# Second-layer products of a graph network moved into the first layer, with half-size buffers for the rest

## Chip, cores and metric

The kernel runs on one core of a Trainium2 chip. The metric is the device time of one execution in microseconds (us); lower is better.

## What is computed

Two message-passing layers over one graph of N = 6250 nodes with 96 features and E = 200000 edges, sorted by destination. The reference, cut:

```python
h = relu(layernorm(x))
w = relu(edge_attr @ W1.T + b1) @ W2.T + b2          # per edge, 17 attributes
agg = segment_sum(w * h[src], dst)                   # first layer
x = x + relu(h @ Ws.T + bs + agg @ Wn.T + bn)
h = relu(layernorm(x))
out = segment_sum(h[src] @ W + b, dst)               # second layer
x = x + out / max(degree, 1)
```

## The kernel before

**First layer.** The edges are taken in 196 groups of 1024, from the last node downwards. For each group GpSimd issues eight indirect DMAs of 128 rows of h (L672, tile gat, four buffers), TensorE computes the edge weights (hidden, L901, tile hid_ps; edge_weights, L910, tile w_ps), VectorE compares the destinations into a one-hot matrix (L1186) and multiplies weights and rows into messages (L1393), and TensorE sums the messages by destination with the one-hot matrix (aggregate, L932, tile agg_ps). VectorE adds that to the sums acc0 in SBUF (add_sums, L1333). GpSimd runs a loop of its own; it waits for msg_done of the group four back, since four message buffers exist, and for the ids that SP loads. The other engines have the same loop over groups written out; each executes its list in order.

**Counts.** The second layer is linear in h, so the kernel doesn't gather a second time. It counts, for windows of 256 destination columns (a turn, 34 in all), how many edges go from each of 49 tiles of 128 source nodes to each column (hot_rows on VectorE, L1320 and L1322; count on TensorE, L923; evict on ScalarE, L779). Turns alternate between two stages in SBUF, stages[0] and stages[1]. When a turn closes (CLOSE[t]), keep writes its counts to counts_dram from ScalarE's queue.

**Products.** The second layer is then, for each turn, a product of the counts with the new h (parts1_rows, three bf16 parts), one matmul for each source tile and each half m of the columns (apply, L945, 291 columns wide). New h exists only once the sums of a block of 7 node tiles are final. The tables FINAL and UPDATE say at which group that is: block 6 at group 16, block 1 at group 124, block 0 after the last group. EARLY[t] is the number of tiles that are ready when turn t closes, from the top down: 0 for turns 0 to 4, 7 for turns 5 to 8, up to 42 for turns 28 to 33. These tiles are multiplied at once from the stage (early_apply), in group CLOSE[t] + 1 for m = 0 and CLOSE[t] + 2 for m = 1: one event. VectorE folds the three parts of each product (fold, L1291), builds a selection matrix (select_nodes, L1295 and L1298), TensorE moves the columns to their nodes (merge, L964) and VectorE adds them to acc1 (merge_add, L1308).

**The end.** Everything else, the list LATE of 39 pieces with 931 (turn, tile) pairs, comes after the last group: SP loads each piece from counts_dram (load_counts, L522) into one of RING = 4 buffers of up to 42 tiles, in turn: the part of acc0 whose sums are final after block 1's update (late0 on), stages[0], the arena, stages[1]. A buffer is loaded again when the piece four back is done (semaphore applied). TensorE's order there is piece r for m = 0, the merge of piece r − 1, piece r for m = 1 (late_apply, L945), over five banks of PSUM. The first two buffers are loaded within the layer, at groups 140 and 190 of SP's list. SP's list runs four groups ahead of the messages: first_ids(g) waits for the messages of group g − 4 (L535). At the same time the last block's new h is computed: VectorE adds products, stores x1 through SP (L516), waits for that store, centres (L1351) and so on; the folds of the first late piece stand behind that in VectorE's list. Last come seven products with w (L1084) and the output.

Of the kernel before, what the change touches and what calls it, by code (L numbers as in the profile page):

```python
# [29 lines left out]
Q = 7  # L30
# [28 lines left out]
MID = 4  # L59

# [61 lines left out]
def ready_tiles(t):  # L122
# [13 lines left out]
assert all(UPDATE[k] not in (CLOSE[t] + 3, CLOSE[t] + 2) for k in UPDATE for t in EVENT)  # L136
assert all(hi - lo <= MOST for _, lo, hi in LATE)

# [11 lines left out]
def parts_wait(t):  # L150

    return DVE_STEPS * (EARLY[t] // Q)


def gnn_program(nc, x, src_ids, src_cols, dst_ids, dst_flat, edge_flat, w1b, w2t, b2, wst, bs, wnt, bn, w, b, out):
# [12 lines left out]
    with ExitStack() as ctx:  # L168
# [105 lines left out]
        ring = [tiles16(acc_rows[0][:, late0:late0 + ARENA], MOST), stages[0], tiles16(arena, MOST), stages[1]]  # L274
# [32 lines left out]
        def early_jobs(t):  # L307

            return 2 * sum(e <= t for e in EVENT)

# [80 lines left out]
        counts_out = [sem(f"counts_out{u}") for u in range(2)]  # L391
        counts_in = [sem(f"counts_in{j}") for j in range(RING)]

# [52 lines left out]
        def _(sp):  # L446
# [100 lines left out]
            for g in range(GROUPS):  # L547
# [319 lines left out]
        def _(pe):  # L867
# [106 lines left out]
            for g in range(GROUPS):  # L974
# [14 lines left out]
                for t in EVENT:  # L989
                    if g == CLOSE[t] + 3:  # L990
                        merge(EVENT[t], 0)
# [8 lines left out]
                for t in EVENT:  # L1000
                    for m in range(CHUNKS):
                        if g == CLOSE[t] + 1 + m:
                            early_apply(t, m)

            def late_apply(r, m):
                t, lo, hi = LATE[r]
                job = 2 * (EVENTS + r) + m
# [4 lines left out]
                pe.wait_ge(folded, max(2 * EVENTS, job - len(banks) + 1))  # L1012
# [7 lines left out]
            for t in EVENT:  # L1020
                if CLOSE[t] + 3 >= GROUPS:
                    merge(EVENT[t], 0)
            for r in range(len(LATE)):
                late_apply(r, 0)
                if r > 0:
                    merge(EVENTS + r - 1, 1 + (r - 1) % 2)
                late_apply(r, 1)
            merge(EVENTS + len(LATE) - 1, 1 + (len(LATE) - 1) % 2)
# [3 lines left out]
            with pe.If(wide > 0):  # L1032
                pe.wait_ge(merge_added, 2 * (EVENTS + len(LATE)))
# [58 lines left out]
        def _(dve):  # L1092
# [287 lines left out]
            for g in range(GROUPS + 1):  # L1380
# [13 lines left out]
                if g > 0:  # L1394

                    dve.wait_ge(agg_done, g)
                    for t in EVENT:
                        if g == CLOSE[t] + 4:
                            dve.wait_ge(merged, EVENT[t] + 1)
                            merge_add(EVENT[t], t)  # L1400
# [7 lines left out]
                for t in EVENT:  # L1408
                    if g == CLOSE[t] + 2:
                        fold(2 * EVENT[t], 0, banks[0])  # L1410
# [174 lines left out]
```

## Time and profile before

| | |
|---|---|
| three runs, median (lowest, highest) | 2377.69 us (2373.88, 2380.24) |
| profiled execution, time | 2373.72 us |
| its span, first to last instruction | 2371.2 us |
| TensorE busy, matmul | 1952.3 us (82%) |
| VectorE busy | 1602.3 us (68%) |
| ScalarE busy | 924.1 us (39%) |
| GpSimd busy | 1534.5 us (65%) |
| TensorE's mean granted clock | 0.880 of full speed |

The profile is of one execution. Busy shares are averages over stages with different limits, so the stages have to be read apart: the first layer up to about 2062 us, the late products from about 2075 to 2340, then the output. Indirect DMAs count as busy on GpSimd while it issues them. The gap of 2.5 us between time and span lies outside the instructions.

### The profile page before, as it was taken

How to read it: one execution, taken by the hardware profiler on the slowest of the kernel's cores; microseconds unless marked ns; L12 is line 12 of the kernel's file. 1: busy time of each engine (PE TensorE's matmuls, PEld its weight loads, DVE VectorE, ACT ScalarE, POOL GpSimd, SP SyncE). 2: the span in 40 equal slices, each digit the busy share in tenths (PEclk: the TensorE clock that was granted, in tenths of full speed). 3: DMA queues.
4: the chain of work that ended last, by engine and by line, in shares of the span. 5: the costliest groups of instructions: out<-in, count | busy, mean ns of one | idle time of the engine just before them, and what ended most of it. 6: DMA issues, size and time to landing. Idle time of an engine off the chain costs nothing.

```text
span 2371.2 us, 43496 instructions
## 1 busy us (share of the span) xinstructions
PE 1952.3 (82%) x13811; PEld 1454.8 (61%) x13812; DVE 1602.3 (68%) x4874; ACT 924.1 (39%) x1562; POOL 1534.5 (65%) x1615
## 2 busy tenths in 40 slices
PE   1558978898989888888888887878786787799997
PEld 1445545565666666666666665666565565677776
DVE  7679877787787778667767777666665777432245
ACT  1115766565565555545543333333332333200001
POOL 4766777777777777777777777777777777500000
PEclk9668999999889999988988887898787787899997
DMA  4334555535343433333333334232323324276553
GB/s 118 90 105 137 181 184 168 169 109 164 109 135 107 147 104 93 95 102 100 86 92 90 94 83 130 65 84 72 75 73 69 80 63 129 81 299 231 202 171 88
DMA packets 172429, 283.08 MB, mean 119 GB/s; under 512 B 88695, under 2 KB 128935, under 8 KB 165722
## 3 DMA queue, kind: packets, MB, share of 16 engines
q1 hardware_dynamic: 117308, 142.47, 18.8%
q0 software_dynamic: 50016, 76.92, 14.9%
q10 hardware_dynamic: 4896, 61.02, 6.6%
q8 instruction: 117, 1.92, 0.3%
q14 instruction: 92, 0.75, 0.1%
HBM read 187.93 MB, written 92.34 MB: 118 GB/s over the span
## 4 chain that ended last, share of the span: by engine, by line
POOL 48%; issue 18%; PE 16%; DVE 8%; DMA 4%; POOLq 1%; SPq 1%; DVEq 0%; ACT 0%; ACTq 0%
POOL gat L672 48%; PE count_ps L945 3%; PE apply_ps L945 3%; PE hid_ps L945 3%; DMA gat<-node_table,idx 2%; PE w_ps L910 2%; PE count_ps L923 2%; DVE h_all L1320 1%; DVE arena L1393 1%; PE agg_ps L932 1%; PE agg_ps L964 1%; DVE h_all L1322 1%; PE count_ps L1084 1%; PE hid_ps L901 0%; DMA x_dram<-xb 0%
## 5 line engine op out<-in xcount | busy, mean ns | idle before, releaser
L672 POOL DMA_INDIRECT gat<-node_table,idx x1563 | 1505.5, 963 | 490.5 <-issue 470.2
L779 ACT ACTIVATE stage_words<-count_ps 128x490 f32 (+6 forms) x1208 | 658.4, 545 | 892.9 <-PE count_ps L923 785.1
L910 PE MATMUL w_ps<-w2t_sb,arena 97*128 97x96 f32 x3136 | 511.1, 318 | 335.8 <-DVE arena L1393 329.3
L910 PEld LDWEIGHTS w_ps<-w2t_sb,arena 97*128 97x128 f32 x3136 | 484.0, 231 | 401.7 <-DVE arena L1393 373.3
L1320 DVE TENSOR_SCALAR h_all<-iota,num_now 128x490 f16<-128x490 f16 (+6 forms) x1568 | 620.8, 396 | 90.4 <-PE count_ps L923 82.2
L923 PE MATMUL count_ps<-h_all 128*128 128x490 f16 (+6 forms) x2416 | 591.8, 352 | 17.8 <-ACT stage_words L779 9.7
L1322 DVE TENSOR_SCALAR h_all<-iota,num_now 128x256 f16<-128x256 f16 (+1 forms) x1568 | 446.1, 285 | 0.0
L1393 DVE TENSOR_TENSOR arena<-w_ps,gat 128x768 f32<-128x768 f32 x196 | 186.8, 953 | 307.2 <-DMA gat<-node_table,idx 303.2
L923 PEld LDWEIGHTS count_ps<-h_all 128*128 128x128 f16 x2416 | 230.4, 111 | 220.0 <-issue 109.0
L932 PEld LDWEIGHTS agg_ps<-hot,arena 128*96 128x96 f32 x3136 | 326.4, 180 | 21.1 <-issue 8.1
L932 PE MATMUL agg_ps<-hot,arena 128*96 128x96 f32 x3136 | 329.7, 263 | 0.0
L719 ACT ACTIVATE arena<-hid_ps 96x1024 f32<-96x1024 f32 x196 | 199.3, 1017 | 126.1 <-PE hid_ps L901 119.8
L945 PE MATMUL apply_ps<-parts_rows,stage_words 128*128 128x291 bf16 x1652 | 218.2, 287 | 0.0
L901 PE MATMUL hid_ps<-arena 54*96 54x512 bf16 x1176 | 201.3, 456 | 0.0
L1186 DVE TENSOR_TENSOR hot<-w_ps,rel 128x768 f32<-128x768 f32 x196 | 185.7, 948 | 10.8 <-PE w_ps L910 10.6
L945 PEld LDWEIGHTS apply_ps<-parts_rows,stage_words 128*128 128x128 f16 x1652 | 160.5, 97 | 51.5
L901 PEld LDWEIGHTS hid_ps<-arena 54*96 54x96 bf16 x1176 | 64.3, 135 | 97.1 <-issue 83.7
L859 ACT ACTIVATE stage_words<-acc 97x896 f32<-97x896 f32 x7 | 6.5, 947 | 259.6 <-DVEq L1532 248.8
L1291 DVE TENSOR_REDUCE merge_rows<-apply_ps 128x97 f32<-128x291 f32 x58 | 26.6, 459 | 93.0 <-PE apply_ps L945 93.0
L1308 DVE TENSOR_TENSOR acc<-acc,agg_ps 97x128 f32 (+1 forms) x136 | 45.8, 337 | 31.6 <-issue 17.6
L1333 DVE TENSOR_TENSOR acc<-acc,agg_ps 96x96 f32 x196 | 47.6, 243 | 18.7 <-PE agg_ps L932 17.4
L945 PE MATMUL hid_ps<-parts_rows,stage_words 128*128 128x291 bf16 x406 | 53.4, 287 | 0.0
(168 smaller groups left out, 1044.3 us busy)
## 6 DMA issues: line engine op xcount, KB each, us to landing
gat<-node_table,idx POOLq DMA_INDIRECT x1563
edge_parts<-arena SPq DMA_DIRECT2D x196, 108.0 KB
arena<-edge_parts SPq DMA_DIRECT2D x392, 54.0 KB
counts_dram<-stage_words ACTq DMA_DIRECT2D x5, 3136.0 KB
arena<-edge_flat SPq DMA_DIRECT2D x49, 288.0 KB
counts_dram<-stage_words ACTq DMA_DIRECT2D x5, 2240.0 KB
counts_dram<-stage_words ACTq DMA_DIRECT2D x4, 2688.0 KB
stage_words<-counts_dram SPq DMA_DIRECT2D x4, 2688.0 KB, 11.1
```

Of the source, the lines that this page charges most:

```text
L672: pool.indirect_dma_start(gat[s][:, j, :], None, table[0], bass.IndirectOffsetOnAxis(ap=idx[s][:, j:j + 1], axis=0)).then_inc(gat_in[s], 16)
L719: nc.scalar.activation(hid[0:D, :], hid_ps[0:D, :], ACT.Relu).then_inc(relu_done, 1)
L779: nc.scalar.activation(stages[t % 2][:, :, bass.ds(at_column + part * x.nodes, x.nodes)], count_ps[fill % BANKS][:, 0:x.keys].rearrange("p ...
L901: last = nc.tensor.matmul(hid_ps[0:D, half * HALF:(half + 1) * HALF], w1_rows[rows, k, :], ea[s][rows, :], start=(k == 0), stop=(k == K3 - 1))
L910: last = nc.tensor.matmul(w_ps[:, j, 0:D], hid[:, j * P:(j + 1) * P], w2t_sb[:, :], start=True, stop=True)
L923: last = nc.tensor.matmul(count_ps[fill % BANKS][:, 0:x.keys].rearrange("p (q r) -> p q r", q=Q), low_hot(v, tile, part * P, (part + 1) * ...
L932: last = nc.tensor.matmul(agg_ps[0:D, 0:W], msg[g % 2][:, j, :], hot32[g % 2][:, j, :], start=(j == 0), stop=(j == J - 1))
L945: last = nc.tensor.matmul(bank, counts[:, tile - lo, m * P:(m + 1) * P], parts1_rows[:, tile, 0:R * D1], start=(tile == lo), stop=(tile == ...
L1186: nc.vector.tensor_tensor(to, iota_ps.unsqueeze(1).to_broadcast(shape), rel[:, g, :].unsqueeze(2).unsqueeze(3).to_broadcast(shape), ALU.is ...
L1320: nc.vector.tensor_scalar(key_hot(v, tile, x), iota16[:, 0:x.keys].rearrange("p (q r) -> p q r", q=Q), now[:, 0, j:j + 1], None, ALU.is_equal)
L1322: last = nc.vector.tensor_scalar(low_hot(v, tile, 0, x.parts * P), iota16[:, 0:x.parts * P], now[:, 1, j:j + 1], None, ALU.is_equal)
L1393: nc.vector.tensor_tensor(msg[g % 2], w_ps[:, :, 0:D], gat[s], ALU.mult).then_inc(msg_done, 1)
```

## The change

The table of events gets 19 more. The five turns 0 to 4 and then turns 5 to 18 have 21 more tiles each multiplied within the first layer, once block 1 is ready, in the slots that no old event takes: the first in group 133, the last in group 180, two groups for each. Their counts aren't in a stage any more; SP loads them again from counts_dram (load_again), into two halves of the part of acc0 that is free by then, in its group slot + 2, which is two groups ahead of the product since its list runs four ahead. A reload waits until the product two reloads back is done. Folds, selection, merge and add are those of every event; a fold now also waits for the merge of the event before.

LATE then holds 532 pairs, again in 39 pieces: 14 of 21 tiles, 9 of 14, 16 of 7, in the order 5 of 21, 5 of 7, 4 of 21, 5 of 14, 5 of 7, 5 of 21, 4 of 14, 6 of 7. The four buffers are halved into eight. The first four are loaded at group 192 of SP's list, two after the last group, and two after its products.

```diff
+AGAIN = 19
...
-EVENT = {t: n for n, t in enumerate(t for t in range(TURNS) if EARLY[t])}
-EVENTS = len(EVENT)
-LATE = [(t, Q, TILES) for t in range(TURNS) if not EARLY[t]] + [(t, 0, TILES - EARLY[t]) for t in range(TURNS) if EARLY[t]] \
-    + [(t, 0, Q) for t in range(TURNS) if not EARLY[t]]
-RING = 4
+class Event:
+    def __init__(self, turn, lo, hi, slot, again=None):
+        self.turn, self.lo, self.hi, self.slot, self.again = turn, lo, hi, slot, again
+HALF_TILES = 21
+LEFT = [(t, TILES - EARLY[t] - n * HALF_TILES) for n in range(2) for t in range(TURNS) if TILES - EARLY[t] - (n + 1) * HALF_TILES >= Q]
+EVENTS = [Event(t, TILES - EARLY[t], TILES, CLOSE[t] + 1) for t in range(TURNS) if EARLY[t]]
+TAKEN = {e.slot + m for e in EVENTS for m in range(CHUNKS)}
+AT = READY[1] + 1
+for n in range(AGAIN):
+    while AT in TAKEN or AT + 1 in TAKEN:
+        AT += 1
+    t, hi = LEFT[n]
+    EVENTS.append(Event(t, hi - HALF_TILES, hi, AT, n))
+    AT += CHUNKS
+EVENTS.sort(key=lambda e: e.slot)
+AGAINS = [e for e in EVENTS if e.again is not None]
+JOBS = CHUNKS * len(EVENTS)
+REST = [min(e.lo for e in EVENTS if e.turn == t) if any(e.turn == t for e in EVENTS) else TILES for t in range(TURNS)]
+LATE = []
+for t, hi in LEFT[AGAIN:]:
+    LATE.append((t, hi - HALF_TILES, hi))
+    REST[t] = hi - HALF_TILES
+LATE += [(t, 0, REST[t]) for t in range(TURNS)]
+RING = 8
...
-        ring = [tiles16(acc_rows[0][:, late0:late0 + ARENA], MOST), stages[0], tiles16(arena, MOST), stages[1]]
+        halves = [tiles16(acc_rows[0][:, late0 + u * ARENA // 2:late0 + (u + 1) * ARENA // 2], HALF_TILES) for u in range(2)]
+        ring = [*[stages[0][:, u * HALF_TILES:(u + 1) * HALF_TILES, :] for u in range(2)], *halves,
+                *[tiles16(arena[:, u * ARENA // 2:(u + 1) * ARENA // 2], HALF_TILES) for u in range(2)],
+                *[stages[1][:, u * HALF_TILES:(u + 1) * HALF_TILES, :] for u in range(2)]]
...
+            def load_again(e):
+
+                if e.again > 1:
+                    sp.wait_ge(applied, CHUNKS * (EVENTS.index(AGAINS[e.again - 2]) + 1))
+                else:
+                    sp.wait_ge(dve_up, (BLOCKS - 2) * DVE_STEPS + 2)
+                sp.wait_ge(counts_out[e.turn % 2], 16 * (e.turn // 2 + 1))
+                sp.dma_start(halves[e.again % 2].rearrange("p t n -> p (t n)"),
+                             counts_dram[e.turn, :, e.lo * CW:e.hi * CW]).then_inc(again_in[e.again % 2], 16)
...
-                if g == UPDATE[1] + 16:
-                    sp.wait_ge(dve_up, 5 * DVE_STEPS + 2)
-                    load_counts(0)
-                if g == GROUPS - 6:
+                for e in AGAINS:
+                    if g == e.slot + 2:
+                        load_again(e)
+                if g == GROUPS - 4:
                     stage_done_with(0)
-                    load_counts(1)
+                    for r in range(4):
+                        if r == 2:
+                            sp.wait_ge(applied, CHUNKS * (EVENTS.index(AGAINS[-1]) + 1))
+                        load_counts(r)
...
-            load_counts(2)
+            for r in range(4, 6):
+                load_counts(r)
             stage_done_with(1)
-            load_counts(3)
+            for r in range(6, RING):
+                load_counts(r)
             store_block(BLOCKS - 1, ORDER[-1])
             for r in range(RING, len(LATE)):
-                sp.wait_ge(applied, 2 * (EVENTS + r - RING + 1))
+                sp.wait_ge(applied, JOBS + CHUNKS * (r - RING + 1))
                 load_counts(r)
-                if r == RING + 1:
+                if r == RING + 3:
...
-            def early_apply(t, m):
-                job = 2 * EVENT[t] + m
-                pe.wait_ge(count_copied, fills_through(END[t] - 1))
-                pe.wait_ge(dve_up, parts_wait(t))
+            def early_apply(n, e, m):
+                job = CHUNKS * n + m
+                if e.again is None:
+                    pe.wait_ge(count_copied, fills_through(END[e.turn] - 1))
+                    counts = stages[e.turn % 2][:, e.lo:e.hi, :]
+                else:
+                    pe.wait_ge(again_in[e.again % 2], 16 * (e.again // 2 + 1))
+                    counts = halves[e.again % 2]
+                pe.wait_ge(dve_up, parts_wait(e.lo))
                 if job > 0:
                     pe.wait_ge(folded, job)
-                lo = TILES - EARLY[t]
-                apply(job, banks[0], stages[t % 2][:, lo:TILES, :], (lo, TILES), m)
+                apply(job, banks[0], counts, (e.lo, e.hi), m)
...
-                        if g == CLOSE[t] + 1 + m:
-                            early_apply(t, m)
+                        if g == e.slot + m:
+                            early_apply(n, e, m)
...
-                for t in EVENT:
-                    if g == CLOSE[t] + 2:
-                        fold(2 * EVENT[t], 0, banks[0])
-                        select_nodes(EVENT[t], t, 0)
-                    if g == CLOSE[t] + 3:
-                        fold(2 * EVENT[t] + 1, 0, banks[0])
+                for n, e in enumerate(EVENTS):
+                    if g == e.slot + 1:
+                        if n > 0:
+                            dve.wait_ge(merged, n)
+                        fold(CHUNKS * n, 0, banks[0])
+                        select_nodes(n, e.turn, 0)
+                    if g == e.slot + 2:
+                        fold(CHUNKS * n + 1, 0, banks[0])
```

TensorE, group 150 of the first layer. w_ps are the edge weights, count_ps the counts, hid_ps the hidden layer, agg_ps the aggregate. Before:

```order
L910 MATMUL w_ps<-w2t_sb,arena 128x96 x4
L923 MATMUL count_ps<-h_all 128x392 x2
L910 MATMUL w_ps<-w2t_sb,arena 128x96 x4
L923 MATMUL count_ps<-h_all 128x392 x2
L901 MATMUL hid_ps<-arena 96x512 x6
L923 MATMUL count_ps<-h_all 128x392 x2
L932 MATMUL agg_ps<-hot_0,arena 96x96 x8
L923 MATMUL count_ps<-h_all 128x392 x2
```

The same group with the change:

```order
L959 MATMUL w_ps<-w2t_sb,arena 128x96 x4
L972 MATMUL count_ps<-h_all 128x392 x2
L959 MATMUL w_ps<-w2t_sb,arena 128x96 x4
L972 MATMUL count_ps<-h_all 128x392 x2
L950 MATMUL hid_ps<-arena 96x512 x6
L972 MATMUL count_ps<-h_all 128x392 x2
L1017 MATMUL agg_ps<-merge_rows 97x128
L1017 MATMUL agg_ps<-merge_rows 97x224
L981 MATMUL agg_ps<-hot_0,arena 96x96 x8
L972 MATMUL count_ps<-h_all 128x392 x2
L994 MATMUL apply_ps<-parts_rows,acc 128x291 x21
```

A product of 21 tiles out of the free part of acc0 stands at the group's end, and the merge of the event before it in front of the aggregate.

SP, its loads from the last group on, L522 (L556 with the change) a piece of counts, L516 (L550) the store of x1. Before:

```order
L535 DMA idx<-src_ids 128x8
L545 DMA arena<-edge_parts 54x512 x2
...
L522 DMA arena<-counts_dram 128x10752
L522 DMA stage_words<-counts_dram 128x10752
L516 DMA x_dram<-xb 128x672
L522 DMA acc<-counts_dram 128x10752
L522 DMA stage_words<-counts_dram 128x10752
L590 DMA h_all<-x_dram 128x4704
```

With the change:

```order
L579 DMA idx<-src_ids 128x8
L589 DMA arena<-edge_parts 54x512 x2
L556 DMA arena<-counts_dram 128x5376
L556 DMA arena<-counts_dram 128x1792
L556 DMA stage_words<-counts_dram 128x1792 x2
L550 DMA x_dram<-xb 128x672
L556 DMA stage_words<-counts_dram 128x1792 x2
L556 DMA acc<-counts_dram 128x5376 x2
L639 DMA h_all<-x_dram 128x4704
```

Ahead of the store stand 21 + 7 + 7 + 7 tiles of counts instead of 42 + 42.

## Rows read from the trace of the kernel before

**Rows 1.** The page's costliest groups: count, busy us, mean ns, idle before.

```profile
L672 POOL DMA_INDIRECT gat<-node_table,idx x1563 | 1505.5, 963 | 490.5 <-issue 470.2
...
L1320 DVE TENSOR_SCALAR h_all<-iota,num_now 128x490 f16<-128x490 f16 (+6 forms) x1568 | 620.8, 396 | 90.4 <-PE count_ps L923 82.2
```

**Rows 2.** GpSimd's gathers, 1000 to 2070 us, and its idle time before them.

```profile
L672 POOL DMA_INDIRECT gat<-node_table,idx x841: 940/944/1751, 1000.3 to 2061.0; - x169
...
  DVE arena L1393: 1.5, 5
```

**Rows 3.** Busy time by stretch; clock, DMA share and GB/s last.

```profile
800.00:1000.00 200.00, 178.12 (x1337) 129.52 (x1336) 148.14 (x456) 110.27 (x195) 151.81 (x159) 0.94 0.38 104
...
1400.00:1600.00 200.00, 166.50 (x1182) 126.04 (x1180) 139.95 (x437) 71.51 (x116) 151.54 (x160) 0.86 0.35 89
1600.00:1800.00 200.00, 159.16 (x1096) 123.67 (x1096) 128.18 (x424) 64.12 (x110) 151.56 (x160) 0.81 0.31 75
...
2100.00:2200.00 100.00, 100.00 (x794) 77.85 (x793) 20.84 (x67) 0.00 (x0) 0.00 (x0) 1.00 0.67 263
```

**Rows 4.** TensorE's timeline in the layer: start us, us, instruction, [idle before].

```profile
1561.42 5.42 PE L945 MATMUL apply_ps<-parts_rows,stage_words 128*128 128x291 bf16 x42
...
1571.84 5.42 PE L945 MATMUL apply_ps<-parts_rows,stage_words 128*128 128x291 bf16 x42
...
1591.82 1.13 PE L910 MATMUL w_ps<-w2t_sb,arena 97*128 97x96 f32 x8 [2.06 <-DVE arena L1393]
...
1601.78 2.02 PE L910 MATMUL w_ps<-w2t_sb,arena 97*128 97x96 f32 x8 [4.53 <-DVE arena L1393]
```

**Rows 5.** TensorE's timeline, first late product, its first merge, and the last merge.

```profile
2075.45 5.42 PE L945 MATMUL apply_ps<-parts_rows,acc 128*128 128x291 bf16 x42
...
2092.00 0.84 PE L964 MATMUL agg_ps<-hot 128*97 128x128 f32 x4 [0.62 <-DVE hot L1298]
...
2338.59 0.81 PE L964 MATMUL agg_ps<-hot 128*97 128x128 f32 x4 [1.19 <-DVE hot L1291]
```

**Rows 6.** SP's timeline: a reload is issued when a piece is done.

```profile
2284.06 0.32 SPq L522 DMA_DIRECT2D arena<-counts_dram  x1
2289.91 0.32 SPq L522 DMA_DIRECT2D stage_words<-counts_dram  x1
2294.01 0.32 SPq L522 DMA_DIRECT2D acc<-counts_dram  x1
...
2308.66 0.32 SPq L522 DMA_DIRECT2D acc<-counts_dram  x1
2311.54 0.32 SPq L522 DMA_DIRECT2D stage_words<-counts_dram  x1
```

**Rows 7.** VectorE's timeline, centring of the last block.

```profile
2086.82 0.86 DVE L1351 TENSOR_TENSOR xb<-xb,stat 128x672 f32<-128x672 f32 x1 [7.38 <-DMA x_dram<-xb]
```

**Rows 8.** DMA issues, 2060 to 2340 us: count, size, median us to landing.

```profile
stage_words<-counts_dram SPq DMA_DIRECT2D x3, 1344.0 KB, 5.8
...
stage_words<-counts_dram SPq DMA_DIRECT2D x5, 448.0 KB, 3.3
```

**Rows 9.** Waits, 1400 to 1900 us: us in total, times, longest.

```profile
DVE arena L1393 <- DMA gat<-node_table,idx: 104.6, 39, 5.0
```

**Rows 10.** Timeline around the reload within the layer.

```profile
1462.52 0.35 SPq L522 DMA_DIRECT2D acc<-counts_dram  x1
...
1473.85 0.96 DVE L1393 TENSOR_TENSOR arena<-w_ps,gat 128x768 f32<-128x768 f32 x1 [5.04 <-DMA gat<-node_table,idx]
```

**Rows 11.** Timeline, a slow gather and the gather beside an event's selection.

```profile
1504.95 0.74 DVE L1127 TENSOR_TENSOR arena<-arena 128x576 f32<-128x576 f32 x1
1505.19 1.32 POOL L672 DMA_INDIRECT gat<-node_table,idx  x1 [0.30 <-issue]
...
1643.15 0.53 DVE L1298 TENSOR_SCALAR merge_rows<-iota,node_now 128x128 f32<-128x128 f16 x2
...
1643.28 0.97 POOL L672 DMA_INDIRECT gat<-node_table,idx  x1 [0.30 <-issue]
```

More of the change, by code:

```diff
@@ L135 @@
 assert all(x.units <= P - NEAR[1][0] and x.keys <= HALF and x.window <= FRONT for x in SECTIONS)
-assert all(UPDATE[k] not in (CLOSE[t] + 3, CLOSE[t] + 2) for k in UPDATE for t in EVENT)
-assert all(hi - lo <= MOST for _, lo, hi in LATE)
+assert all(UPDATE[k] not in (e.slot + 1, e.slot + 2) for k in UPDATE for e in EVENTS)
+assert all(0 < hi - lo <= HALF_TILES for _, lo, hi in LATE) and AT < GROUPS - 4
+assert all(b.slot >= a.slot + CHUNKS for a, b in zip(EVENTS, EVENTS[1:]))
+assert all(sum(hi - lo for u, lo, hi in [*LATE, *((e.turn, e.lo, e.hi) for e in EVENTS)] if u == t) == TILES for t in range(TURNS))
 def fills_through(c):
@@ L307, in early_jobs @@
         def early_jobs(t):
-            return 2 * sum(e <= t for e in EVENT)
+            return CHUNKS * max([n + 1 for n, e in enumerate(EVENTS) if e.again is None and e.turn <= t], default=0)
         r_x1 = stage_words[0]
@@ L391, in gnn_program @@
         counts_out = [sem(f"counts_out{u}") for u in range(2)]
+        again_in = [sem(f"again_in{u}") for u in range(2)]
         counts_in = [sem(f"counts_in{j}") for j in range(RING)]
@@ L1019, in _ @@
             update_products(w_ps, ORDER[-1], 0, Q).then_inc(products_done, 1)
-            for t in EVENT:
-                if CLOSE[t] + 3 >= GROUPS:
-                    merge(EVENT[t], 0)
+            for n, e in enumerate(EVENTS):
+                if e.slot + 2 >= GROUPS:
+                    merge(n, 0)
             for r in range(len(LATE)):
@@ L1025, in _ @@
                 if r > 0:
-                    merge(EVENTS + r - 1, 1 + (r - 1) % 2)
+                    merge(len(EVENTS) + r - 1, 1 + (r - 1) % 2)
                 late_apply(r, 1)
-            merge(EVENTS + len(LATE) - 1, 1 + (len(LATE) - 1) % 2)
+            merge(len(EVENTS) + len(LATE) - 1, 1 + (len(LATE) - 1) % 2)
             pe.wait_ge(bad_ready, 1)
@@ L1396, in _ @@
                     dve.wait_ge(agg_done, g)
[L1397 to L1400, printed above, removed]
+                    for n, e in enumerate(EVENTS):
+                        if g == e.slot + 3:
+                            dve.wait_ge(merged, n + 1)
+                            merge_add(n, e.turn)
                     for n, k in enumerate(ORDER[:-1]):
@@ L1407, in _ @@
                     add_sums(g - 1).then_inc(added, 1)
-                for t in EVENT:
-                    if g == CLOSE[t] + 2:
-                        fold(2 * EVENT[t], 0, banks[0])
-                        select_nodes(EVENT[t], t, 0)
-                    if g == CLOSE[t] + 3:
-                        fold(2 * EVENT[t] + 1, 0, banks[0])
+                for n, e in enumerate(EVENTS):
+                    if g == e.slot + 1:
[3 more added lines that the diff above has]
+                        select_nodes(n, e.turn, 0)
+                    if g == e.slot + 2:
+                        fold(CHUNKS * n + 1, 0, banks[0])
                 for n, k in enumerate(ORDER[:-1]):
@@ L1446, in _ @@
             features(n)
-            for t in EVENT:
-                if CLOSE[t] + 4 > GROUPS:
-                    dve.wait_ge(merged, EVENT[t] + 1)
-                    merge_add(EVENT[t], t)
+            for n, e in enumerate(EVENTS):
+                if e.slot + 3 > GROUPS:
+                    dve.wait_ge(merged, n + 1)
+                    merge_add(n, e.turn)
+            n = BLOCKS - 1
             centers(n)
             variances(n)
-            fold(2 * EVENTS, 1, banks[0])
+            fold(JOBS, 1, banks[0])
             normals(n)
-            fold(2 * EVENTS + 1, 1, banks[1])
-            select_nodes(EVENTS, LATE[0][0], 1)
+            fold(JOBS + 1, 1, banks[1])
+            select_nodes(len(EVENTS), LATE[0][0], 1)
             rests(n, k)
@@ L1459, in _ @@
             for r in range(len(LATE)):
-                event, u = EVENTS + r, 1 + r % 2
+                event, u = len(EVENTS) + r, 1 + r % 2
                 if r > 0:
```

20 lines of the change are left out of this document (10 added, 10 removed).

## The prediction

> **What bounds the kernel now.** I read the busy table first. GpSimd issues 1563 indirect gathers of 963 ns, and the idle time in front of them is all "issue", about 0.3 us each [rows 1]. From 1000 us on its own row shows 841 gathers between 1000.3 and 2061.0: (2061.0 − 1000.3)/840 = 1.263 us per gather, 8 per group of 1024 edges, so 10.1 us per group. Only 1.5 us of that stretch went to waiting for VectorE, in five waits [rows 2]. So the first layer runs at the pace of the gathers and ends when the last of them ends, near 2062 us; nothing that fits beside them costs time.
>
> Second, the stretches. Behind the gathers TensorE is busy 166.5 of 200 us at 1400 to 1600 and 159.2 at 1600 to 1800, at granted clocks of 0.86 and 0.81, against 178.1 at 0.94 between 800 and 1000, where GpSimd still issued 159 gathers. From 2100 on TensorE is 100% busy at 1.00 and GpSimd does nothing [rows 3]. That end is TensorE's alone.
>
> Third, TensorE's timeline in the layer. A slot that carries a product of 42 tiles takes 1571.84 − 1561.42 = 10.42 us from product to product, of which the product is 42 × 0.125 = 5.25, so the rest of a group is 5.17 us. A group without a product then waits: w_ps at 1601.78 had stood idle 4.53 us for the messages and then ran at half speed (2.02 us for 8 matmuls instead of 1.13); after an idle time of 2.06 us, at 1591.82, it ran at full speed [rows 4]. So a slot without a product has 10.1 − 5.2 = 4.9 us free at full clock.
>
> Fourth, the end. It goes from 2075.45 (first late product) to the last merge at 2338.59: 263.1 us [rows 5]. SP issues a reload each time a piece is done, so the distance between its rows is the price of a piece: 5.85 us for 21 tiles, 4.10 for 14, 2.88 for 7, where VectorE's fold and select set the pace and not 14 × 0.125 = 1.75 [rows 6].
>
> **The change, part by part.**
> *The end.* Before: 39 pieces with 931 tiles. After: again 39 pieces, with 532 tiles: 14 of 21, 9 of 14 and 16 of 7. By the steps above that is 14 × 5.85 + 9 × 4.10 + 16 × 2.88 = 81.9 + 36.9 + 46.1 = 164.9 us. Before, in the same manner (14 tiles more are 14 × 2 × 0.125 = 3.5 us, so 11.11 for 42, 9.35 for 35 and 7.60 for 28): 9 × 11.11 + 5 × 9.35 + 5 × 7.60 + 5 × 5.85 + 4 × 4.10 + 11 × 2.88 = 262.1, which with 0.6 us of stall is what the trace has. The products removed, 399 × 2 × 0.125 = 99.8 us, are thus worth 97.2, since five of the new 7-tile pieces pay the VectorE floor.
>
> *The stall at its start.* TensorE can do three products before it needs VectorE's first fold; that fold stands behind the centring of the last block, which waited 7.38 us for the store of x1, queued behind loads of counts [rows 7]. The first merge of a late piece came at 2092.00 after 0.62 us idle [rows 5]. After, three products of 21 tiles end at 2075.45 + 7.9 = 2083.3 instead of 2091.4. The loads in front of the store are 42 tiles instead of 84: 1344 KB took 5.8 us and 448 KB 3.3 [rows 8], for 21 + 7 + 7 + 7 tiles some 10 to 12 us from 2068 on when they overlap, so the store lands near 2080.5 and the merge, 5.2 us behind the centring as before, comes at 2085.7. The stall is 2.4 us: 1.8 more than now. At the ends: nothing more than now, or the store as late as now (merge at 2092.0, stall 8.7, 8.1 more).
>
> *Feeding the end.* One piece in three needs 1344 KB within 5.85 us, the rest need less, and the other seven buffers hold at least 7 × 2.88 = 20 us of work against landing times of 3.3 to 5.8 us [rows 8]. I take no wait. After the first eight pieces 406 tiles remain to be loaded; at the 21-tile load's rate (64 KB × 406/1344 × 5.8 = 112 us, and 2352 KB for x1, 10 us more) they fit in the 165.
>
> *Products in the layer.* 19 events of two products of 21 tiles fill 38 slots between groups 133 and 181, which with the five old events of 42 tiles there leaves hardly one free. Each slot gets 2.63 us and every second one a merge of 0.6: 5.2 + 2.6 + 0.3 = 8.1 us against 10.1. An old slot takes 10.4 and the next ones win that back. Cost 0, and since idle falls to about 2 us, [rows 4] say that the clock stays up. The cover is the gather pace; without it they would cost 38 × 2.63 + 19 × 0.6 = 111 us.
>
> *VectorE in the layer.* Each event adds two folds of 0.46, a copy of 0.16, selects of 0.53, and two adds with their issue (about 1.5): 3.1 us in two groups. VectorE waits for the gather in 39 of some 48 groups of 1400 to 1900, 104.6 us, 2.2 per group [rows 9], against 3.1 × 19/49 = 1.2 per group added. Cost 0. The new wait of a fold for the merge before it is on a merge that stands a group earlier on TensorE.
>
> *SP and the reloads.* A reload waits for the product two events back, which ends 8 us after its group's messages; the ids and edge loads queued behind it on SP wait for the next group's messages anyway, 10 us after. The gathers run with four message buffers, nearly 30 us ahead. On the DMA engines: the one reload of this kind now (2688 KB, issued 1462.52) made the messages wait 5.04 us, to 1473.85 [rows 10]; no wait of GpSimd followed [rows 2]. Nineteen of half that size, one per 20 us, delay one group in two by up to 5 us, inside that lead. Cost 0 to GpSimd, bounds 0 and 19 × 5.8 (below).
>
> *Gathers slowed by VectorE.* The slow gathers that I looked up stand beside VectorE's operations on two SBUF operands: 1.32 us at 1505.19 next to L1127. Next to an event's selects (1643.15) the gather took 0.97 instead of 0.94 [rows 11]. Nineteen more events: 19 × 0.03 × 2, about 1 us.
>
> **Sum.** 2373.7 (the profiled execution, span 2371.2) − 97.2 + 1.8 + 1 = 2279.3. That execution is 4.0 us below the median of the three runs, 2377.7, so against the median 2283.3; I say 2283. A measurement tells about 0.3% or 7 us.
>
> **The rivals.**
> *GpSimd locked out by the added VectorE work.* In this kernel it would be: each event's copy and two selects hold the gathers for their whole time, 19 × (0.16 + 0.53) = 13 us, giving 2296. For it: VectorE does slow some gathers. Against it: the 0.97 us in [rows 11], and the 1568 operations of L1320, a tensor_scalar too and 8 in every group, beside gathers whose median is 0.944 [rows 1, 2]. The Trainium skill (SBUF — State Buffer, Who interferes with whom) says that a VectorE copy or tensor_scalar that enters a mode using both ports takes the pair shared with GpSimd exclusively, and the other side fully blocks. By that rule the sum would be the 2296. Chance 0.05.
>
> *The layer becomes TensorE's or VectorE's.* With every slot filled there is 2 us of slack per group; reload contention, half-clock spells after a late gather (0.9 us for each eight matmuls of w_ps) and the old 42-tile slots could eat it. If the 49 groups took 11 us, the lag would be 49 × 0.9 = 44 us less the lead of 27: 17 us, so 2300. Against: 800 to 1000 us, where the load was the same and nothing was lost. Chance 0.09.
>
> *Slower than before: the reload stops the gathers.* If a reload's packets kept GpSimd's descriptors from being taken, each would cost GpSimd its landing time: 19 × 5.8 = 110 us, giving 2393. It decides above 95.4/19 = 5.0 us per reload. Against: [rows 2, 10], a load of twice the size and no stop of GpSimd. Chance 0.03.
>
> *The change does less than it says*, the end being fed too slowly: then up to 10 us of waits in it, 2293. Chance 0.03.
>
> **How the numbers follow.** Forecast 0.80, lockout 0.05, lag 0.09, slower 0.03, fed too slowly 0.03. The forecast's own spread is the stall (−2 to +6) and the runs' spread (−4 to +3): 2276 to 2292. Taking in the lockout and the slow feed makes it 2275 to 2298; the lag's upper part and the slower case stay out. Faster by over 0.3%: 0.96; within: 0.01; slower: 0.03.
>
> **What would show it.** Right: last gather still near 2062 us and GpSimd at 159 to 160 gathers per 200 us between 1400 and 1900; TensorE's granted clock there above 0.9; late products from about 2075 to about 2243; pieces of 5.85, 4.10 and 2.88 us; one stall of 2 to 3 us at the first late merge. Wrong: gathers that wait for VectorE, a last gather behind 2070, or TensorE waiting for counts loads in the end.

## The result and the profile after

The changed kernel takes 2276.05 us, median of four runs (2275.58 to 2278.73), against 2376.43 of the kernel before measured beside it (2373.88 to 2380.24): a ratio of 0.9579, 95% interval 0.9562 to 0.9595, 100.4 us less. The profiled execution took 2275.58 us; its span is 2273.4, which is 97.8 less than the span before.

The page's costliest group of the kernel after, columns as in [rows 1]:

```profile
L721 POOL DMA_INDIRECT gat<-node_table,idx x1563 | 1505.2, 963 | 491.5 <-issue 470.9
```

Its gathers on GpSimd, 1000 to 2070 us: shortest, median and longest in ns, start of the first and the last, then the idle time before them put down to VectorE (us, times):

```profile
L721 POOL DMA_INDIRECT gat<-node_table,idx x843: 940/945/1533, 999.5 to 2062.1; - x169
...
  DVE arena L1446: 0.9, 3
```

Against [rows 1, 2] hardly anything moved: 963 ns each as before, the last at 2062.1 instead of 2061.0, three waits for VectorE instead of five. The first layer still runs at the pace of the gathers, and 19 more events lie beside them.

The stretches after, columns as in [rows 3]:

```profile
800.00:1000.00 200.00, 180.19 (x1348) 129.14 (x1346) 150.19 (x464) 112.19 (x198) 152.16 (x158) 0.95 0.39 104
1400.00:1600.00 200.00, 179.98 (x1363) 138.37 (x1361) 148.50 (x470) 68.77 (x111) 151.56 (x160) 0.92 0.42 116
1600.00:1800.00 200.00, 182.77 (x1477) 143.11 (x1476) 143.17 (x481) 64.21 (x111) 151.55 (x160) 0.96 0.47 136
2100.00:2200.00 100.00, 97.44 (x749) 74.91 (x747) 50.90 (x168) 0.00 (x0) 0.00 (x0) 1.00 0.66 250
```

Between 1400 and 1800 TensorE is busy 37.1 us longer than before, VectorE 23.5 us, GpSimd the same: taken as one stretch, it holds 319 gathers in both. TensorE's granted clock rose from 0.86 and 0.81 to 0.92 and 0.96. At the higher clock the old work takes less time too, so the busy time grew by less than the added work: between 1600 and 1800 there are 381 more matmuls for 23.6 us.

TensorE's timeline after, three filled slots, then the start and the end of the late products:

```profile
1601.20 2.79 PE L994 MATMUL apply_ps<-parts_rows,acc 128*128 128x291 bf16 x21
1605.45 1.13 PE L959 MATMUL w_ps<-w2t_sb,arena 97*128 97x96 f32 x8 [1.45 <-DVE arena L1446]
...
1610.72 2.79 PE L994 MATMUL apply_ps<-parts_rows,acc 128*128 128x291 bf16 x21
1613.49 1.13 PE L959 MATMUL w_ps<-w2t_sb,arena 97*128 97x96 f32 x8
...
1617.11 0.76 PE L1017 MATMUL agg_ps<-merge_rows 128*97 128x128 f32 x4
...
1619.36 2.79 PE L994 MATMUL apply_ps<-parts_rows,acc 128*128 128x291 bf16 x21
...
2060.49 5.42 PE L994 MATMUL apply_ps<-parts_rows,stage_words 128*128 128x291 bf16 x42
...
2074.62 2.79 PE L994 MATMUL apply_ps<-parts_rows,stage_words 128*128 128x291 bf16 x21
2077.25 5.41 PE L994 MATMUL hid_ps<-parts_rows,stage_words 128*128 128x291 bf16 x42
2084.38 0.84 PE L1017 MATMUL agg_ps<-hot 128*97 128x128 f32 x4 [1.72 <-DVE hot L1351]
...
2090.32 0.76 PE L1017 MATMUL agg_ps<-hot 128*97 128x128 f32 x4
...
2096.16 0.76 PE L1017 MATMUL agg_ps<-hot 128*97 128x128 f32 x4
...
2240.60 0.81 PE L1017 MATMUL agg_ps<-hot 128*97 128x128 f32 x4 [1.20 <-DVE hot L1344]
```

A filled slot goes 8.6 to 9.5 us from product to product (1601.20, 1610.72, 1619.36) and waits 0 to 1.5 us for messages, where an empty one waited 4.53 and fell to half clock [rows 4]. The end runs from 2074.62 to 2240.60: 166.0 us instead of 263.1 [rows 5], with a piece of 21 tiles 5.84 us from merge to merge, as in [rows 6].

Before, the product of 42 tiles that stands at 2060.49 above took longer, at a mean granted clock of 0.86 instead of 1.00:

```profile
2060.57 6.29 PE L945 MATMUL apply_ps<-parts_rows,stage_words 128*128 128x291 bf16 x42
```

VectorE's timeline after, the last add of the layer and the centring of the last block:

```profile
2078.90 0.39 DVE L1361 TENSOR_TENSOR acc<-acc,agg_ps 97x224 f32 x1 [0.50 <-DVE acc L1361]
2079.20 0.85 DVE L1404 TENSOR_TENSOR xb<-xb,stat 128x672 f32<-128x672 f32 x1
```

The waits after, 1400 to 1900 us, columns as in [rows 9]:

```profile
DVE arena L1446 <- DMA gat<-node_table,idx: 84.3, 37, 4.1
```

The centring has no wait in front of it, against 7.38 us for the store in [rows 7]. VectorE still waits for gathers in 37 groups, 20.3 us less than in [rows 9]: it had room.

### The profile page after: what moved, and what is told of

It is laid out like the page before. It is cut to its first block, busy times and chain, and to the rows that moved or that the text cites. A ratio compares the mean times of both kernels' runs of the same rounds, so it can differ in the third digit from the quotient of the medians.

```text
span 2273.4 us, 44052 instructions
## 1 busy us (share of the span) xinstructions
PE 1913.4 (84%) x13887; PEld 1426.1 (63%) x13888; DVE 1636.0 (72%) x5007; ACT 925.8 (41%) x1562; POOL 1534.2 (67%) x1615
## 4 chain that ended last, share of the span: by engine, by line
POOL 54%; issue 20%; PE 13%; DVE 7%; DMA 1%; POOLq 1%; DVEq 0%; ACT 0%; ACTq 0%
POOL gat L721 54%; PE apply_ps L994 3%; PE count_ps L994 2%; PE hid_ps L994 2%; PE w_ps L959 2%; PE count_ps L972 1%; PE agg_ps L981 1%; DMA gat<-node_table,idx 1%; PE agg_ps L1017 1%; DVE arena L1446 1%; PE hid_ps L950 1%; DVE h_all L1373 1%; PE count_ps L1137 1%; DVE hot L1344 1%; DVE acc L1361 0%
## 5 line engine op out<-in xcount | busy, mean ns | idle before, releaser
L959 PE MATMUL w_ps<-w2t_sb,arena 97*128 97x96 f32 x3136 | 485.2, 306 | 274.1 <-DVE arena L1446 267.7
L959 PEld LDWEIGHTS w_ps<-w2t_sb,arena 97*128 97x128 f32 x3136 | 458.3, 220 | 337.7 <-DVE arena L1446 309.9
L972 PE MATMUL count_ps<-h_all 128*128 128x490 f16 (+6 forms) x2416 | 580.0, 347 | 18.3 <-ACT stage_words L828 11.2
L981 PEld LDWEIGHTS agg_ps<-hot,arena 128*96 128x96 f32 x3136 | 316.1, 175 | 21.2 <-issue 8.2
L981 PE MATMUL agg_ps<-hot,arena 128*96 128x96 f32 x3136 | 319.9, 258 | 0.0
L994 PE MATMUL apply_ps<-parts_rows,stage_words 128*128 128x291 bf16 x1582 | 208.6, 287 | 0.0
L1239 DVE TENSOR_TENSOR hot<-w_ps,rel 128x768 f32<-128x768 f32 x196 | 185.9, 949 | 11.5 <-PE w_ps L959 11.4
L950 PE MATMUL hid_ps<-arena 54*96 54x512 bf16 x1176 | 193.6, 441 | 0.0
L994 PE MATMUL apply_ps<-parts_rows,acc 128*128 128x291 bf16 x868 | 115.4, 287 | 0.0
L1344 DVE TENSOR_REDUCE merge_rows<-apply_ps 128x97 f32<-128x291 f32 x96 | 43.8, 456 | 83.7 <-PE apply_ps L994 82.7
L994 PEld LDWEIGHTS apply_ps<-parts_rows,acc 128*128 128x128 f16 x868 | 84.1, 97 | 25.5
L1361 DVE TENSOR_TENSOR acc<-acc,agg_ps 97x128 f32 (+1 forms) x174 | 58.6, 337 | 38.1 <-issue 17.9
```

What stands on the lines that cost most here:

```text
L950: last = nc.tensor.matmul(hid_ps[0:D, half * HALF:(half + 1) * HALF], w1_rows[rows, k, :], ea[s][rows, :], start=(k == 0), stop=(k == K3 - 1))
L959: last = nc.tensor.matmul(w_ps[:, j, 0:D], hid[:, j * P:(j + 1) * P], w2t_sb[:, :], start=True, stop=True)
L972: last = nc.tensor.matmul(count_ps[fill % BANKS][:, 0:x.keys].rearrange("p (q r) -> p q r", q=Q), low_hot(v, tile, part * P, (part + 1) * ...
L981: last = nc.tensor.matmul(agg_ps[0:D, 0:W], msg[g % 2][:, j, :], hot32[g % 2][:, j, :], start=(j == 0), stop=(j == J - 1))
L994: last = nc.tensor.matmul(bank, counts[:, tile - lo, m * P:(m + 1) * P], parts1_rows[:, tile, 0:R * D1], start=(tile == lo), stop=(tile == ...
L1239: nc.vector.tensor_tensor(to, iota_ps.unsqueeze(1).to_broadcast(shape), rel[:, g, :].unsqueeze(2).unsqueeze(3).to_broadcast(shape), ALU.is ...
```

## The experiments

Each ran beside the kernel before, whose median there was 2375.85 us (e1, e3, e4, e5), 2375.14 (e2, e6, e7, e8) and 2380.87 (e9, e10, e11). Ratios are medians against that neighbour, with the 95% interval. The columns "last gather" (its start) and "rest" (span minus that) split each profiled execution where the gathers end.

| kernel | median us | ratio (interval) | last gather | rest |
|---|---|---|---|---|
| before | 2376.43 | 1 | 2061.0 | 310.2 |
| the change | 2276.05 | 0.9579 (0.9562–0.9595) | 2062.1 | 211.3 |
| e1 halves only | 2397.38 | 1.0094 (1.0077–1.0111) | 2062.6 | 331.1 |
| e8 halves only, store first | 2389.42 | 1.0058 (1.0041–1.0074) | 2065.9 | 322.0 |
| e2 10 products | 2343.13 | 0.9864 (0.9847–0.9880) | 2068.1 | 274.0 |
| e3 products twice | 2282.73 | 0.9612 (0.9596–0.9628) | 2066.0 | 211.2 |
| e4 reloads twice | 2279.23 | 0.9604 (0.9587–0.9622) | 2064.0 | 212.5 |
| e5 four buffers | 2276.76 | 0.9590 (0.9574–0.9606) | 2060.4 | 212.5 |
| e6 22 products | 2266.40 | 0.9550 (0.9531–0.9569) | 2060.5 | 199.8 |
| e7 24 products | 2260.42 | 0.9515 (0.9499–0.9531) | 2065.7 | 193.6 |
| e9 the change, store first | 2282.06 | 0.9588 (0.9575–0.9601) | 2069.1 | 211.2 |
| e10 22 products, store first | 2266.90 | 0.9528 (0.9515–0.9541) | 2064.2 | 198.4 |
| e11 e7 once more | 2263.18 | 0.9500 (0.9487–0.9512) | 2070.1 | 191.3 |

### What does each half of the change do alone?

**e1, halves only.**

```diff
-AGAIN = 19
+AGAIN = 0
...
-                            sp.wait_ge(applied, CHUNKS * (EVENTS.index(AGAINS[-1]) + 1))
+                            sp.wait_ge(dve_up, (BLOCKS - 2) * DVE_STEPS + 2)
```

> No product is moved into the layer (the count of added events is 0), the end has the eight half buffers and 58 pieces: 33 of 21 tiles, 9 of 14, 16 of 7. Theory (the gain is TensorE work taken out of the end and hidden under the gathers): the end lasts 33 x 5.85 + 9 x 4.10 + 16 x 2.88 = 276 us instead of 263, so 12 to 14 us slower than before. Rival (the finer buffers bring part of the gain): not slower than before, or faster.

Slower than before by 21.5 us, more than the 12 to 14 expected. The timeline of e1, VectorE's row and TensorE's:

```profile
2087.12 0.86 DVE L1404 TENSOR_TENSOR xb<-xb,stat 128x672 f32<-128x672 f32 x1 [7.99 <-DMA x_dram<-xb]
...
2092.31 1.49 PE L1017 MATMUL agg_ps<-hot 128*97 128x128 f32 x4 [9.12 <-DVE hot L1351]
2093.59 3.56 PE L994 MATMUL count_ps<-parts_rows,stage_words 128*128 128x291 bf16 x21
```

The sum for the pieces held: from the first late product (2075.15) to the last merge (2361.05), less the stall, it is 276.8 us, where 276 were expected. The surplus stands here. All four loads in front of the store of x1 are of 21 tiles, 84 in all as before, so the centring is as late as before, but three products of 21 tiles cover 7.9 us of it and not 15.8. The stall is 9.12 us, the merge behind it runs at half clock (1.49 us instead of 0.76), and the product behind that at a mean of 0.77 (3.56 us instead of 2.79).

**e8, the same with the store first.**

```diff
             sp.wait_ge(agg_done, GROUPS)
+            store_block(BLOCKS - 1, ORDER[-1])
             for r in range(4, 6):
...
-            store_block(BLOCKS - 1, ORDER[-1])
```

> The kernel with no product moved and eight half buffers, which stalled 9.1 us at the first late merge, with one edit: SP issues the store of the last block's x1 ahead of the loads of the fifth to eighth piece. Theory (the stall is the store queued behind 84 tiles of loads): TensorE's idle time before the first late merge falls from 9.1 to 1.7 to 2.5 us, and the time by 7 us. Rival (the stall has another cause, such as the fold's place behind the last block's steps): still 9 us.

8.0 us less than e1. TensorE's timeline of e8:

```profile
2087.89 0.84 PE L1017 MATMUL agg_ps<-hot 128*97 128x128 f32 x4 [1.43 <-DVE hot L1351]
```

The stall is 1.43 us; so e1's was the store's place in its queue. The loads of the fifth to eighth piece now leave behind the store, and nothing waits for them. What is left is the price of halving itself, 322.0 − 310.2 = 11.8 us. From the first late product (2078.41) to the last merge (2355.24), less the stall, it is 275.4 us against 262.5 before, 12.9 more. Most of that is not VectorE's floor. There are 58 pieces instead of 39, and each has a merge of its own: 5.85 us for a piece of 21 tiles less two products of 2.63 is 0.59, and 19 × 0.59 = 11.2 us. The floor, 2.88 − 2 × 0.875 − 0.59 = 0.54 us for a piece of 7 tiles, comes in for only five more pieces, 2.7 us. The two together are an estimate of 13.9.

**e2, ten products.** Only `AGAIN = 10`.

> The change with 10 products of 21 tiles moved instead of 19; the late list has 48 pieces, 23 of 21 tiles. Theory (each moved event takes 5.85 us out of the end and costs the layer nothing): the end lasts 217.5 us plus the stall; the first pieces are 21 tiles, so 84 tiles lie ahead of the store and the stall is 9 us instead of 2: 9 x 5.85 + 7 = 60 us slower than the change, 2336. Rival (moved work is partly paid in the layer, so half of it gives more than half): clearly below 2330.

67 us slower than the change where 60 were expected; the rival's bound of 2330 is excluded. Behind the last gather it is 62.7 us. The stall is 8.00 us (the centring waited 6.52 for the store: 84 tiles ahead of it again), and the last gather came at 2068.1, 6 us behind that of the change. Whether the edit is to blame for that is answered by e9.

### What hides the work in the layer?

**e3, each of the 19 products computed twice** (the second result overwrites the first).

```diff
+                if e.again is not None:
+                    for tile in range(e.lo, e.hi):
+                        nc.tensor.matmul(banks[0], counts[:, tile - e.lo, m * P:(m + 1) * P], parts1_rows[:, tile, 0:R * D1],
+                                         start=(tile == e.lo), stop=(tile == e.hi - 1))
                 apply(job, banks[0], counts, (e.lo, e.hi), m)
```

> The change, with every one of the 38 added products in the layer done twice into the same bank (the second pass starts the sum anew). Theory (a slot has 4.9 us free and the gathers run some 27 us ahead): a slot takes 5.2 + 5.25 + 0.3 = 10.7 us against 10.1, over 49 groups 30 us of lag, of which the lead takes nearly all: 0 to 8 us slower than the change. Rival (the slots have no room beyond what the change uses): 38 x 2.63 = 100 us slower than the change.

Its stretches, columns as above:

```profile
1400.00:1600.00 200.00, 191.08 (x1505) 149.17 (x1506) 142.04 (x450) 66.75 (x107) 151.85 (x159) 0.95 0.41 112
1600.00:1800.00 200.00, 200.00 (x1691) 160.17 (x1689) 134.50 (x453) 60.69 (x103) 151.40 (x160) 1.00 0.46 130
```

38 more products of 2.63 us, 100 us of TensorE, fill it between 1600 and 1800 completely at full clock, and GpSimd still issues 160 gathers. The rest behind the last gather is that of the change to 0.1 us. The median is 6.7 us above the change, within the 0 to 8 expected.

Part of that is the edit's own. GpSimd's waits in e3 from 1000 us on (us in total, times, longest), and its longest wait in the timeline:

```profile
POOL gat L721 <- DMA idx<-src_ids: 7.4, 7, 4.2
...
1824.55 0.94 POOL L721 DMA_INDIRECT gat<-node_table,idx  x1 [4.24 <-DMA idx<-src_ids]
```

The change has no wait for ids there. In e3 SP waited 13.2 us for the product two reloads back, issued its reload at 1815.84, and the ids stood behind that in its list, at 1816.23. Beyond the 0.3 us that stand before every gather GpSimd's waits for ids are 5.3 us, enough for the delay of the last gather against the change (3.9 us). So GpSimd's lead was used up near 1824 us: a second set of 38 products, 100 us of TensorE, still fits but for some 5 us.

**e4, each reload done twice**, the second after the first has landed. TensorE waits for both, in an edit left out here.

```diff
-                sp.dma_start(halves[e.again % 2].rearrange("p t n -> p (t n)"),
-                             counts_dram[e.turn, :, e.lo * CW:e.hi * CW]).then_inc(again_in[e.again % 2], 16)
+                for copy in range(2):
+                    sp.dma_start(halves[e.again % 2].rearrange("p t n -> p (t n)"),
+                                 counts_dram[e.turn, :, e.lo * CW:e.hi * CW]).then_inc(again_in[e.again % 2], 16)
+                    sp.wait_ge(again_in[e.again % 2], 16 * (2 * (e.again // 2) + copy + 1))
```

> The change, with every one of the 19 reloads in the layer done twice, one after the other, SP waiting for each to land. Theory (reloads only delay messages, inside the lead): within 3 us of the change, GpSimd's gathers still at 1.26 us each. Rival (a reload costs the layer its landing time, hidden in the change only because there is one): 19 x 6 = 114 us slower, or any part of it.

Its stretches:

```profile
1400.00:1600.00 200.00, 181.66 (x1394) 141.32 (x1393) 148.26 (x470) 70.69 (x114) 151.31 (x160) 0.91 0.53 159
1600.00:1800.00 200.00, 175.41 (x1444) 141.11 (x1442) 140.08 (x471) 62.12 (x107) 151.76 (x159) 0.93 0.59 180
```

They move 43 and 44 GB/s more than those of the change and hold 160 and 159 gathers. A reload that stopped GpSimd would have cost 110 us here; the median is 3 us above. Eight gathers waited for ids, 3.4 us in all, which is 1.0 beyond the usual 0.3 each.

**e5, four buffers of 21 tiles instead of eight.**

The ring, which is the main edit (the loads within and behind the layer are cut to match):

```diff
-RING = 8
+RING = 4
...
+        ring = [stages[0][:, 0:HALF_TILES, :], halves[0], tiles16(arena[:, 0:ARENA // 2], HALF_TILES), stages[1][:, 0:HALF_TILES, :]]
```

> The change with its list of late pieces, but four buffers of 21 tiles instead of eight. Theory (the end is TensorE's, the loads have room): 0 to 4 us slower than the change, the waits at the places where pieces of 21 tiles follow pieces of 7. Rival (eight buffers are what keeps the end fed): 15 us slower or more.

No difference (0.9590 against 0.9579, the intervals overlap), and no wait for counts in the end; the stall is 2.33 us. Eight buffers bring nothing that the halving itself doesn't: they are there because a product of 21 tiles needs only half a buffer.

### What is left, and is the layer full?

**e6, 22 products.** Only `AGAIN = 22`.

> The change with 22 products moved, up to group 187; the late list has 36 pieces, two of 21 tiles ahead of those that need the last block. Theory (slots up to the layer's end are as free as the others): 3 x 5.85 = 17.6 us faster than the change, 2258 to 2260. Rival (the last groups are needed as they are, the lag meets the loads for the end): less than 10 us.

A miss: 2258 to 2260 us were expected, and 2266.40 came. The medians of the change and of e6 are 9.6 us apart, where the rival said less than 10, and the intervals of the two ratios overlap. Behind the last gather the profiled execution is 11.5 us shorter, not 17.6. The pieces gave 16.4 (147.9 us from the first late product to the last merge less the stall, against 164.3). Three other terms took back 4.9: the stall 1.8, the wait at the end 2.1, and 1.1 at the start, as the first late product came 13.6 us behind the last gather instead of 12.5. The timeline of e6, VectorE's row and TensorE's:

```profile
2080.43 0.86 DVE L1404 TENSOR_TENSOR xb<-xb,stat 128x672 f32<-128x672 f32 x1 [1.58 <-DMA x_dram<-xb]
...
2085.61 0.84 PE L1017 MATMUL agg_ps<-hot 128*97 128x128 f32 x4 [3.50 <-DVE hot L1351]
```

The store is waited for again, 1.58 us. The wait behind the last merge for ScalarE is 6.23 us instead of 4.18 (6.28 in e10, 3.98 in e7); its cause stays open.

**e7, 24 products.** Three remainders of 21 tiles are split into 14 and 7, so that three pieces need no rows of block 0, and the loads into the reload buffers come after SP's loop.

```diff
+AGAIN = 24
...
+for t in (19, 20, 21):
+    LATE.append((t, Q, REST[t]))
+    REST[t] = Q
...
-                    for r in range(4):
-                        if r == 2:
-                            sp.wait_ge(applied, CHUNKS * (EVENTS.index(AGAINS[-1]) + 1))
+                    for r in range(2):
                         load_counts(r)
...
             sp.wait_ge(agg_done, GROUPS)
+            sp.wait_ge(applied, CHUNKS * (EVENTS.index(AGAINS[-1]) + 1))
+            for r in range(2, 4):
+                load_counts(r)
```

> 24 products moved, up to group 191, the last free slots of two groups before the last event. Three pieces of 14 tiles, cut from turns 19 to 21, stand first in the late list, since every other piece needs the last block; the loads into the two reload buffers stand after SP's last group. 37 pieces: 6 of 21, 12 of 14, 19 of 7. Theory: 6 x 5.85 + 12 x 4.10 + 19 x 2.88 = 139.0 us for the end instead of 164.9, and the stall grows by 2.8 us, since three products of 14 tiles end earlier: 23 us faster than the change, 2253. Rival: loads late in the layer delay the last messages, and the stall is bigger: 2260 or more.

17.7 us less than the change behind the last gather, where 23 were expected; the median, 2260.42, is 7 above the forecast of 2253 and just at the rival's 2260. TensorE's timeline of e7:

```profile
2059.99 3.73 PE L963 MATMUL w_ps<-w2t_sb,arena 97*128 97x96 f32 x16 [4.53 <-DVE arena L1450]
2063.52 2.77 PE L985 MATMUL agg_ps<-hot,arena 128*96 128x96 f32 x16
2066.08 6.46 PE L998 MATMUL apply_ps<-parts_rows,stage_words 128*128 128x291 bf16 x42
...
2090.52 1.49 PE L1021 MATMUL agg_ps<-hot 128*97 128x128 f32 x4 [3.99 <-DVE hot L1355]
```

The w_ps of the last group waited 4.53 us for VectorE's messages, and what follows ran at a granted clock of 0.50 (16 matmuls of agg_ps in 2.77 us instead of 1.52) and then 0.83 (the product of 42 tiles in 6.46 instead of 5.42). So the first late product came 15.4 us behind the last gather and not 12.5. The pieces took 141.5 us instead of 139.0. The stall of 3.99 us is not the store's: three products of 14 tiles are 5.3 us, and VectorE's chain lets the first late merge start 9.4 us behind the first late product (2081.12).

**e9, the change with the store first**, edit as in e8.

> The changed kernel with the store of x1 ahead of the loads of the fifth to eighth piece. In the changed kernel the centring of the last block (2079.20) did not wait for the store any more, and the stall of 1.72 us is VectorE's own chain. Theory: then nothing is left to gain, the stall stays at 1.4 to 1.8 us and the ratio is that of the change, 0.956 to 0.960 (2272 to 2280 us). Rival, that the 42 tiles of loads still hold up the store: the stall falls below 1 us and the time by 2 us or more.

The stall is 1.80 us, the ratio that of the change: nothing was left to gain. The median, 2282.06, is above the 2272 to 2280 expected. And it shows something else. GpSimd's view of e9, 1000 to 2070 us:

```profile
L721 POOL DMA_INDIRECT gat<-node_table,idx x844: 941/947/1572, 1000.0 to 2069.1; - x169
```

Up to the last group e9 has the instructions of the change, and its last gather came 7.0 us later: (2069.1 − 1000.0)/843 = 1.268 us per gather against (2062.1 − 999.5)/842 = 1.262. The kernel before was slower beside it too, 2380.87 us against 2376.43. The pace is 5 us of the 7, the rest arose before 1000 us. GpSimd had no wait for ids there; the gathers themselves took 0.963 us on average instead of 0.957. So the same instructions can gather at a pace half a per cent apart, and e10, measured beside e9, had its last gather at 2064.2. A last gather between 2060 and 2070 alone says nothing of an edit; GpSimd's waits, as in e3, do.

**e10, 22 products with the store first.**

> 22 products in the layer, and the store ahead of the later loads. With 22 the centring waited 1.58 us for the store and the stall was 3.50. Theory: that wait goes, the stall is about 1.9 us, and the time 2264 to 2266 against 2266.4 without the reorder (ratio 0.952 to 0.955); the rest of the stall is VectorE's chain of 9.4 us against 7.9 us of products. Rival, that the stall has another cause than the store: it stays above 3 us.

TensorE's timeline of e10:

```profile
2087.74 0.84 PE L1017 MATMUL agg_ps<-hot 128*97 128x128 f32 x4 [1.44 <-DVE hot L1351]
```

The stall fell by 2.1 us, to below the 1.9 expected, and the rest by 1.4 (199.8 to 198.4). The ratio went from 0.9550 to 0.9528 with intervals that overlap, and the median of 2266.90 lies above the 2264 to 2266 expected.

**e11, e7 once more.**

> The kernel with 24 products once more, unchanged, to tell what belongs to it. Its last gather ended at 2065.7, 3.6 us behind that of the change; the kernels so far lie between 2060.4 and 2068.1 in no order of products or loads. Theory: this is drawn anew in each execution, so the last gather lies anywhere between 2060 and 2068 now, the stall is again 3.5 to 4.5 us, since its first three products are of 14 tiles (5.3 us against VectorE's 9.4), and the median lies within 5 us of 2260. Rival, that 24 products slow the gathers: the last gather is behind 2064 again.

GpSimd's gathers in e11 from 1000 us on:

```profile
L725 POOL DMA_INDIRECT gat<-node_table,idx x846: 941/947/1635, 999.4 to 2070.1; - x170
```

A stall of 4.00 us, a ratio of 0.9500 (0.9487 to 0.9512). The last gather was late again, at 2070.1, outside the 2060 to 2068 expected and where the rival asked for it. But e9, measured beside it, was nearly as late with 19 products (2069.1), GpSimd waited for no ids in e11, and e10 with 22 came at 2064.2. That 24 products add nothing to the gathers isn't shown by this. Of the versions tried this one has the lowest medians.

## Why the prediction was right, and where its numbers were off

**The bound.** That the layer goes at the gathers' pace and hides what fits was right. Doubling the added products (e3) or the reloads (e4) moved the time by 7 and 3 us where the doubled work is 100 us of TensorE or 110 us of transfers. The prediction put the ids queued behind a reload at nothing, inside GpSimd's lead. With 19 events that held: no gather waited for ids from 1000 us on. The lead has an end: the waits for ids added 5.3 us in e3 and 1.0 in e4.

**The end.** Forecast 164.9 us for the pieces, measured 166.0 − 1.7 = 164.3, against 262.5 without the stall before: 98.3 less, forecast 97.2. This is the whole gain; the span fell by 97.8. The forecast's prices by size of piece hold in other lists too: 276 us forecast and 275.4 measured in e8, 217.5 and 219.4 in e2. All five kernels with the list of the change (the change, e3, e4, e5, e9) took 164.3.

**The stall.** Half of the mechanism was right, and the term was a little too big: 1.72 us, not 2.4. The shorter cover and the 5.18 us from the centring to the merge were as forecast. The wait for the store was not: it landed before 2079.20 and not near 2080.5, and the centring waited for VectorE's own operations before it. With the store gone as a cause (e9) the stall stays, at 1.80: VectorE's chain ends 9.8 us behind the start of the first late product (2074.62 to 2084.38), the three products 8.0. The upper bound, 8.7 us of stall for a store as late as before, was real: e1 and e2 have 9.12 and 8.00.

**The layer's cost.** Forecast 1 us for slowed gathers. The last gather did come 1.1 us later, but by e9 that can't be credited to the change. A gather took 0.957 us on average in the layer, 0.958 before. And the first late product came 0.8 us earlier: the 42-tile product before it ran at full clock, 5.42 us at 2060.49, where the kernel before took 6.29. The prediction had no term for that: it comes from the product's clock (1.00 against 0.86) and not from the gathers.

**The sum.** 2279.3 forecast for the profiled execution, 2275.6 measured: 1.1 from the pieces, 0.7 from the stall, 1.8 from the start of the late products, 0.1 elsewhere. The other 3.2 us up to 2283 came from setting the forecast 3.7 above a profiled execution, as the kernel before had it; the changed kernel's lies 0.5 below its median.

**The rivals.** *GpSimd locked out*: 13 us more in gathers would be 0.015 us more in the mean gather behind 1000 us; it fell by 0.001, from 0.958 to 0.957. The Trainium skill (SBUF — State Buffer, Who interferes with whom) says that VectorE's copies and tensor_scalars in a mode with both ports block GpSimd. No block shows in this trace, but it doesn't show either that the added copies and selects ran in such a mode, so the rule itself isn't tested. *The layer becomes TensorE's or VectorE's*: not at 19 events. With the added products doubled (e3) TensorE was 100% busy between 1600 and 1800, and this rival began: the lead ran out near 1824, for 5.3 us. *The reload stops the gathers*: excluded by e4. *The end is fed too slowly*: excluded, even with four buffers (e5). None of the rivals shows in the result.

## What to carry to other kernels

Where one engine sets the pace at a fixed rate, find what work is left for the time after it, and ask which of its inputs are final early; moving it costs little if it is cut so that the number of pieces stays the same (39 here), since each piece has a merge to pay. When the gaps were filled here, TensorE's granted clock rose from 0.81 to 0.96 between 1600 and 1800. When loads are split or reordered, look at what small store stands behind them in the same queue and who waits for it. And split each execution at the end of the bounding stage before comparing two kernels: here the rest came back within 0.1 us in e3 and e9 beside the change, where the last gather moved by up to 7. In e7 and e11, one kernel twice, it came back only within 2.3 us, of which 1.5 lie ahead of the first late product (15.4 and 13.9 us behind the last gather).

## What was not expected of the hardware

- The same list of instructions gathered at 1.262 and at 1.268 us per gather, with the mean gather 0.957 and 0.963 us and the median 945 and 947 ns.
- A 336 KB store took over 10 us (issued 2076.66, waited for until 2087.12 in e1) behind four loads of 1344 KB in its queue, and at most 3.1 us (2076.14 to 2079.20) behind one of 1344 KB and three of 448 KB.
- Between 1400 and 1800 us 43 GB/s of additional loads, at a DMA share of 0.53 and 0.59, left the number of gathers at 319, the same as without.
